# Spread zero writes, more early scatters, and staggered first loads in a two-layer mixture of experts

## What was changed

The nine and eight zero writes are issued one in each step of the attention loops, from step 8 on, and no longer all behind the loop; the wait for them stays at the end. `EARLY` goes from 24 to 36 scatters. In both routed expert stages the first six loads stand outside the loop, and each from the third on waits until the load two places before it has landed. In the second routing the load of group 1 waits until group 0 has landed.

```diff
--- before.py
+++ after.py
@@ -346,6 +346,8 @@
                     dst, src = x[:, size * g:size * (g + 1), :], x_in[size * P * g:size * P * (g + 1), :]
                     src = src.rearrange("(t p) d -> p t d", p=P)
                 else:
+                    if g == 1:
+                        sp.wait_ge(group_in[0], 16)
                     wait(sp, added, g - 1)
                     dst, src = got[i][:], results[0][TOP * size * P * g:TOP * size * P * (g + 1), :]
                     src = src.rearrange("(t p k) d -> p t k d", p=P, k=TOP)
@@ -555,7 +557,11 @@
                 return
             for semaphore in tile_in:
                 sp.sem_inc(semaphore, START)
-            over_tiles(sp, 0, tiles, load)
+            for i in range(UNROLL):
+                if i > 1:
+                    sp.wait_ge(tile_in[i - 2], Tile(0, i - 2).loaded())
+                load(Tile(0, i))
+            over_tiles(sp, UNROLL, tiles, load)
 
         @block.tensor
         def _(pe):
@@ -811,13 +817,12 @@
     def wait_for_all(pool):
         pool.wait_ge(scattered, 16 * TOP * TILES)
 
-    def zero_pads(sp, zeroed):
-
-        for e in range(routing.experts + 1):
+    def zero_pads(sp, zeroed, e):
+
+        if 0 <= e <= routing.experts:
             r = sp.value_load(routing.pad_row[0:1, e:e + 1], min_val=0, max_val=rows.shape[0] - FT)
             sp.dma_start(rows[bass.ds(r, FT), :].rearrange("(s p) d -> p s d", p=P),
                          zero[:].unsqueeze(1).to_broadcast([P, FT // P, ROW])).then_inc(zeroed, 16)
-        sp.wait_ge(zeroed, 16 * (routing.experts + 1))
 
     return scatter, wait_for_all, zero_pads
 
@@ -1114,7 +1119,8 @@
                 if live(t): load_for_scores(t)
                 if live(t - 1): load_for_shifted(t - 1)
                 if live(a): store_parts(a)
-            zero_pads(sp, pads_zeroed)
+                zero_pads(sp, pads_zeroed, t - 8)
+            sp.wait_ge(pads_zeroed, 16 * (routing.experts + 1))
             sp.wait_ge(max_in, 16 * BATCH)
 
 
@@ -1299,7 +1305,7 @@
             scattered_all(pool)
 
 
-EARLY = TOP * 12
+EARLY = TOP * 18
 
 
 def attention(nc, x, xnT, const, w_q, w_k, w_v, routing, scatter, scattered_all, zero_pads):
@@ -1392,7 +1398,8 @@
             for s in range(BATCH):
                 wait(sp, v_ready, s - XT + 1)
                 sp.dma_start(xT[s % XT][:], xnT[:, s * SEQ:(s + 1) * SEQ]).then_inc(xT_in[s % XT], 16)
-            zero_pads(sp, pads_zeroed)
+                zero_pads(sp, pads_zeroed, s - 8)
+            sp.wait_ge(pads_zeroed, 16 * (routing.experts + 1))
             for i in range(XT):
                 sp.wait_ge(xT_in[i], 16 * BATCH // XT)
```

## The computation

```python
x = encodings                                    # 32 x 256 x 128, float32
xn = layernorm(x)
x = x + attention16(xn) + experts8_top2(xn)      # 16 heads, causal; experts 128 -> 512 -> 128, gelu
xn = layernorm(x)
x = x + attention1(xn) + shared(xn) + experts7_top2(xn)   # 1 head; swiglu 128 -> 512 -> 128
```

## Where the time went without the edit

| what | value |
|---|---|
| time, median of 3 runs | 1652.6 us (1651.39 to 1655.1) |
| profiled execution | 1652.99 us, span 1651.4 us |
| PE, DVE, ACT, POOL busy | 88%, 70%, 48%, 46% of the span |
| scatters `rows_in<-xn` (POOL) | 256, mean 968 ns |
| zero writes `rows_in<-zero` | 17, 132 KB each, 2.1 us to landing |
| loads of rows and weights, first expert stage | 132 KB, 2.7 us; 578 KB, 4.6 us to landing |
| load `route_got<-rows_out` | 8, 1,024 KB each, 5.5 us to landing |

### Its profile

One profiled execution on the slowest core, in us unless ns is written; L12 is line 12 of the kernel. 1 busy time (PEld: TensorE's weight loads), 2 busy tenths in 40 slices (PEclk: granted clock), 3 DMA queues, 4 the chain that ended last, 5 costly groups with the idle time before them and its releaser, 6 DMA issues. The chain is left out here.

```text
span 1651.4 us, 37167 instructions
## 1 busy us (share of the span) xinstructions
PE 1447.8 (88%) x11608; PEld 1225.4 (74%) x11608; DVE 1152.2 (70%) x3281; ACT 787.2 (48%) x1631; POOL 755.6 (46%) x880
## 2 busy tenths in 40 slices
PE   4659999999999968999991558994999999987999
PEld 4635555555555548999991557994999999987998
DVE  7676766766666725777775955554888888875777
ACT  4325565665665545666652424552444444432222
POOL 1036666666666633555551147771444444441110
PEclk9999999999999998999996558997999999998999
DMA  5167776776776628888874422235666676733331
GB/s 156 65 176 195 182 182 179 185 181 178 186 178 179 162 54 253 249 250 250 249 213 134 148 97 79 90 110 169 217 216 215 216 214 219 212 114 98 85 86 57
DMA packets 193684, 275.69 MB, mean 167 GB/s; under 512 B 22672, under 2 KB 154256, under 8 KB 193584
## 3 DMA queue, kind: packets, MB, share of 16 engines
q1 hardware_dynamic: 173488, 229.72, 49.6%
q0 software_dynamic: 20096, 44.73, 8.1%
HBM read 193.29 MB, written 71.63 MB: 160 GB/s over the span
## 5 line engine op out<-in xcount | busy, mean ns | idle before, releaser
L782 POOL DMA_INDIRECT rows_out<-experts_y,experts_target x282 | 289.9, 1028 | 338.5 <-DVE experts_y L736 187.7
L1202 DVE TENSOR_REDUCE att_maxima<-att_bank_s 128x2 f32<-128x512 f32 (+1 forms) x384 | 257.3, 686 | 130.3 <-PE att_bank_s L942 130.1
L809 POOL DMA_INDIRECT rows_in<-xn,routing_slot x256 | 247.8, 968 | 135.5 <-issue 61.8
L603 PE MATMUL experts_y_ps<-experts_pack,experts_hT 128*128 128x128 f32 x2256 | 274.6, 275 | 0.0
L603 PEld LDWEIGHTS experts_y_ps<-experts_pack,experts_hT 128*128 128x128 f32 x2256 | 264.3, 192 | 0.0
L592 PE MATMUL experts_hid_ps<-experts_x_high,experts_w_high 128*128 128x256 f32 x844 | 250.9, 297 | 0.0
L592 PE MATMUL experts_hid_ps<-experts_x_high,experts_w_low 128*128 128x256 f32 x844 | 239.1, 283 | 0.0
L592 PE MATMUL experts_hid_ps<-experts_x_low,experts_w_high 128*128 128x256 f32 x844 | 238.9, 283 | 0.0
L1144 ACT ACTIVATE att_probs_a<-att_bank_t 128x512 f32<-128x512 f32 x256 | 152.6, 599 | 166.2 <-PE att_bank_t L971 166.2
L971 PE MATMUL att_bank_t<-member,att_k_dense 98*128 98x512 f32 x384 | 184.8, 483 | 2.2 <-ACT att_probs_a L1144 1.1
L938 PE MATMUL att_bank_s<-member,att_q_dense 96*128 96x512 f32 x384 | 171.4, 449 | 13.5 <-DMA member<-stacks 8.6
(11 more groups left out here) (192 smaller groups left out, 2902.0 us busy)
## 6 DMA issues: line engine op xcount, KB each, us to landing
experts_pack<-in_packs SPq DMA_DIRECT2D x70, 768.0 KB, 4.5
experts_pack<-in_packs SPq DMA_DIRECT2D x71, 578.0 KB, 4.6
member<-stacks SPq DMA_DIRECT2D x256, 96.0 KB
experts_tok<-rows_in SPq DMA_DIRECT2D x141, 132.0 KB, 2.7
stacks<-att_parts SPq DMA_DIRECT2D x64, 256.0 KB
att_q_dense<-stacks SPq DMA_DIRECT2D x32, 384.0 KB
att_k_dense<-stacks SPq DMA_DIRECT2D x32, 384.0 KB
xnT<-route_xnT_now SPq DMA_DIRECT2D x16, 512.0 KB, 2.8
```

What stands on the lines that cost most here:

```text
L603: last = nc.tensor.matmul(y_ps[j % 2][:, s, :], hT[j % 2][:, c, s * P:(s + 1) * P], wp(j)[:, o + c * D:o + (c + 1) * D], start=(c == 0), s ...
L782: nc.gpsimd.indirect_dma_start(rows_out, at, y[j % NY][:, s, :], None).then_inc(y_out[j % NY], 16)
L809: nc.gpsimd.indirect_dma_start(rows, at, xn[:, t, :], None).then_inc(scattered, 16)
L1202: nc.vector.reduce_max(maxima[s % 2][:, t, members[0]:members[-1] + 1, g], bank_s[u % 3][:].rearrange("p (m k) -> p m k", m=len(members)), ...
```

## On the chip

About level: a run takes 0.47% less time than it did.

The changed kernel takes 1644.86 us (median of 4 runs, 1644.06 to 1646.57) against 1652.96 us before (1651.39 to 1655.1): ratio 0.9953, 95% interval 0.9937 to 0.9969, so it is faster by 0.5%, more than the measurement is uncertain. The profiled execution took 1646.57 us with a span of 1644.9 us; before it was 1652.99 us and 1651.4 us, so the two traces differ by 6.5 us, less than the medians (8.1 us), as the profiled execution after is the slowest of its four.

What follows compares the result with a forecast made beforehand. No single engine was taken as the bound, but the seams between stages where every engine waits at a barrier. -8.0 + 0.7 - 0.5 = -7.8 gave 1644.8 us from 1652.6; predicted 1645.0 us, 8 times in 10 between 1639 and 1654.

Steps and rivals of the forecast that it cites:

- The long seam shrinks to 3.6 us, -8.0 us.: End of the second attention: twelve fewer scatters let GpSimd finish 15.0 us earlier, seam 11.6 to 3.6 us, -8.0 us.
- The moved scatters cost 0.7 us in the routing.: Second routing: the twelve moved scatters end at 984.9 us against 984.2 for the last VectorE operation, +0.7 us.
- The first routing load lands 0.5 us earlier when it is alone in flight.: Second routing: the first load, which VectorE awaits, no longer shares its transfer with the next one, estimated -0.5 us.
- Staggered expert loads, 0 us.: Expert stages: successive loads already leave about 2.5 us apart, so the third waits little longer, 0 us.
- Spread zeros, 0 us.: Attention stages: the zero writes end neither stage, so spreading them removes nothing from the path, 0 us.
- The feared cost in the first attention: First attention: nine zero transfers of about 1.1 us issue each on SyncE hold up TensorE's row loads.
- GpSimd must still see its scatters finished: End of the second attention: explanation given for the 8.0 us of extra seam, not shown by the trace.
- If the long seam has another cause, about 1651.5 us: End of the second attention: if the 8.0 us belong to something else, about 1651.5 us is left.
- zeros that hold up loads, about 1658 us: First attention: nine zero transfers delay SyncE's loads for TensorE while the seam stays, about 1658 us.

## Review

### Why the prediction came out right, and where three terms were wrong

The main cause is the one that was forecast. With 24 early scatters GpSimd ended the second attention together with VectorE, and the seam, from there to the next stage's first load, took another 11.6 us; with twelve scatters moved into the routing ahead of it GpSimd ended 14.4 us before the arithmetic and the next stage began after 1.4 us. The move alone gave 1645.8 us against 1653.0 us; all the rest of the change alone gave 1652.0 us, no difference from the kernel before (ratio 0.9997, 0.9987 to 1.0006). The changed kernel took 1644.9 us where 1645.0 us was forecast.

That the sum fits so well is partly luck, as three terms are off, by -2.2, +3.1 and +0.5 us, and in part make up for one another. By the two traces the change is worth 6.5 us, by the medians 8.1 us, and 7.8 us had been forecast:

- *The long seam shrinks to 3.6 us, -8.0 us.* The mechanism held and the size was short: -10.2 us. The 3.6 us taken as the floor is the end of the first attention, where GpSimd itself does the last arithmetic and then leaves. It is no end free of scatters: GpSimd stands for 2.3 us ahead of the 114th of that stage's 128 scatters, and the 15 from there on would be 1.2 us of the 3.6 us, as an estimate at 0.082 us each; the rest above 1.6 us stays open. Where VectorE ended the second attention and GpSimd had been done for long, the seam was 1.4 to 1.6 us.
- *The moved scatters cost 0.7 us in the routing.* They cost 3.8 us there. The step looked only at when the last scatter ends (985.8 us against 985.0 us for VectorE in the changed kernel) and gave the leaving cost to one stage alone. GpSimd had it at the end of the routing too: with 36 scatters there the next load came 4.1 us behind the last of them, with 68 it came 6.7 us behind. With 32 early scatters and nothing else changed, GpSimd was over before VectorE, the routing's seam was 1.1 us, and the kernel took 1643.5 us.
- *The first routing load lands 0.5 us earlier when it is alone in flight.* It does not: VectorE's first operation starts 5.52 us behind the issue of that load before, 5.50 us after. The second load cost the first one nothing here, and the 0.5 us had been worked out from no row.
- *Staggered expert loads, 0 us.* Held: from the first load to TensorE's first tile it is 5.18 us before and 5.11 us after in the first expert stage, 5.94 and 5.82 us in the second. The third tile's load leaves 0.7 and 1.5 us later behind the first one than before, and the time from the second stage's first load to the end is the same within 0.2 us.
- *Spread zeros, 0 us.* Held: with the zeros left in one row at the end and 36 early scatters, the seam is about as short (1.6 us against 1.4 us). The feared cost in the first attention did not come: its end moved by less than 0.6 us.
- *"GpSimd must still see its scatters finished".* Half right. In the kernel before with two tiny writes of GpSimd around its wait for the scatters' landing, that wait was over 1.35 us behind the last scatter's end; the write placed behind it ran at 1119.84 us, and the next stage's first load left only at 1130.06 us. The 8.5 us beyond an ordinary seam of 1.6 us lie in leaving the stage, behind that wait.
- *If the long seam has another cause, about 1651.5 us; zeros that hold up loads, about 1658 us.* Neither came about. Without the gain at the seam the forecast's own terms give 1652.6 + 0.7 - 0.5 = 1652.8 us, not 1651.5 us, and the 1658 us rests on no sum.

In the Trainium skill, the page "Perfetto Trace Analysis" (section "DMA Instruction — SWDGE (GPSIMD)") says that the profiler ends a GpSimd transfer when its last descriptor is written, not when the data has moved. The trace with the two tiny writes agrees: the last scatter's record ends at 1118.49 us, and the wait for its landing lasts until 1119.84 us. It is one more reason not to take the end of such a row for the end of GpSimd's part in a stage.

What GpSimd does in those 0.082 us a scatter stays open: no row of the trace stands there, and no run here tells what the work is. That the time goes by the number of its scatters is shown; that GpSimd itself works through it, and does not wait for something else, is not.

### What to carry to other kernels

When the next stage starts late behind the last visible instruction, compare that seam with one that another engine ends, and let the difference be a candidate for moving work off the engine that ends last; two tiny marks on that engine, ahead of its last wait and behind it, tell whether it waits or leaves. Scatters moved from a stage carry their leaving cost into the stage that takes them, so fill that stage's idle time only up to its end minus that cost: here 32 fitted and 36 were 3.8 us too late. Spreading the zero writes and spacing the first loads, which ended no stage here, made no difference that could be measured (ratio 0.9997, 0.9987 to 1.0006).

### What was not expected of the hardware

- Leaving a stage cost GpSimd 0.082 us for each indirect scatter it had issued there: in the second attention 8.5 us for 104 (with or without a pause of 17.8 us among them), 4.9 us for 60, 0.6 us for 7 behind a stop. In the routing 32 more scatters (68 against 36) added 2.6 us, 0.081 us each.
- GpSimd stops ahead of the 114th scatter of a stage, and where a run could tell, the cost counted afresh from there: 3.15 us of idle time when the second attention had 120 scatters, and in the kernel before 2.3 us in the first attention, which has 128, and 1.4 and 2.0 us in the expert stages, where scatters in the same place of the loop follow after 0.15 to 0.3 us. In the second expert stage the second scatter of a tile follows the first after 0.30 us, but the 114th after 1.98 us with nothing to wait for (the three rows are the 112th to the 114th):

```profile
1418.08 1.21 POOL L782 DMA_INDIRECT rows_out<-experts_y,experts_target  x1 [0.30 <-issue]
1421.69 0.96 POOL L782 DMA_INDIRECT rows_out<-experts_y,experts_target  x1 [2.40 <-DVE experts_y L736]
1424.63 0.96 POOL L782 DMA_INDIRECT rows_out<-experts_y,experts_target  x1 [1.98 <-issue]
```

That may be why the expert stages, with 142 and 140 scatters, are left quickly: the next stage's first load comes 4.4 and 4.3 us behind their last scatter, where 0.082 us for each of them would be over 11 us. It was not tried there, and why the stop comes at the 114th stays open.
